# Issuing half of the x loads of a first phase from ScalarE's queue instead of SyncE's

## The chip, the cores and the metric

The kernel runs on one core of a Trainium2 chip. The metric is the device time of one execution in microseconds (us). The engines are called as in the profile: PE (TensorE's matmuls) and PEld (its weight loads), DVE (VectorE), ACT (ScalarE), POOL (GpSimd), SP (SyncE).

## What is computed

The input x is 8 images of 256 x 256 pixels with 64 channels, in float32. Two residual layers follow each other, each with a group normalisation ahead of it (32 groups of 2 channels, statistics over the whole image):

```
x = x + spectral(gn(x))      # rfft2, 64 x 32 low modes times complex 64x64 weights, irfft2
x = x + conv3x3(gn(x))       # 3x3, stride 1, padding 1, 64 -> 64 channels
```

## The kernel before

The kernel has a setup and three phases, each a block of instruction streams, one per engine, tied by semaphores that the code increments and waits on by hand. The first phase, `phase_a` (from L230), reads all of x once and makes two things of it: the 64 x 32 low Fourier modes of every image, and the sums of squares for the first normalisation. The second, `phase_m`, multiplies the modes by the weights. The third, `phase_b`, goes back to pixels, does the convolution and writes the output.

The change touches only the first phase. There an image is 16 chunks of 16 rows (`RC`, `CPI`), and a chunk is 1 MB of x, 128 partitions with 16 rows of 512 bytes each. The chunks live in a ring of 8 slots (`NX = 8`, tile `xt`, which the profile calls room). Chunks are numbered 0 to 15 in an image, and slot u holds chunks u and u + 8 of each image.

- **SP** issues the loads (L293). A chunk takes two DMAs of 512 KB, rows 0 to 7 and rows 8 to 15; each adds 16 to the slot's semaphore `x_in[u]`, and whoever reads the chunk waits for both. First all 8 slots are filled. Then a loop takes the slots in turn: it waits until the chunk in the slot has been transformed (`dft_done`, L300) and squared (`sq_done`, L301), and issues both halves of the chunk 8 places on.
- **PE** transforms each chunk along a row of pixels (L366, eight records a chunk in the trace). Between the chunks of one image it does the rest of the image before: four transforms over the rows (L324, behind chunks 1, 3, 6 and 9), four groups of transposes of the modes (L335, behind chunks 10 to 13), and behind chunk 15 two small matmuls for the sums (L345, L347), which wait until all modes have been evacuated (`xc_evac`). Then come 64 transposes of the image itself in 16 groups of four (L377), over four banks that ACT (even groups, L421) and DVE (odd groups, L514) evacuate in turn: the fifth group needs ACT's first evacuation.
- **ACT** squares each chunk (L414). The squares of chunk 2 and of five others go to GpSimd, which adds them up (L540, `POOL_ADDS`), the rest to DVE, which sums them (L447); ACT waits until the buffer that it will write has been read. Behind chunks 11 to 14 it evacuates the modes of the image before, `take_modes`, four activations each (L396). After chunk 15 it evacuates the even transposes (L421).
- **DVE** evacuates each transformed chunk (L505), sums squares, and evacuates the rest. **POOL** adds squares and stores the modes.

The loops over images 1 to 7 are loops on the chip (`Fori`), whose counters sit in registers; the first image is written out by itself, as it has no image before it. These lines of ACT set the order around the change:

```
for n in range(CPI):
    act.wait_ge(x_in[n % NX], (b * (CPI // NX) + n // NX) * 32 + 32)
    ...
    nc.scalar.activation(to, xt[:, n % NX, :, :].rearrange("p r e -> p (r e)"),
                         ACT.Square).then_inc(sq_done, 1)
    if not first and n - 1 in TURN_AT:
        take_modes(b - 1, TURN_AT.index(n - 1))
```

Of the kernel before, what the change touches and what calls it, by code (L numbers as in the profile page):

```python
# [34 lines left out]
B, H, W, C = 8, 256, 256, 64  # L35
# [5 lines left out]
RC = 16  # L41
CPI = H // RC
# [182 lines left out]
def weight_pairs(w_pair):  # L225

    return [w.rearrange("i o (m k) y -> m i o (k y)", k=2 * KC) for w in w_pair]


def phase_a(nc, x, w_pos, modes_x, ps, con, con_in, ident, ones, mean0, dev0, room, late, xs, xc, w_first, xs_in, xc_stored, xc_last):  # L230
# [6 lines left out]
    NX = 8  # L237
# [14 lines left out]
    x_v = x.rearrange("b (n r) (p j) c -> (b n) p r (j c)", r=RC, j=2)  # L252
    with ExitStack() as ctx:
        sb = lambda name, shape, dt=F32: ctx.enter_context(nc.sbuf_tensor(name, shape, dt))
        sem = lambda name: ctx.enter_context(nc.semaphore(name))
        xt = room[:, :].rearrange("p (u r e) -> p u r e", u=NX, r=RC)
# [11 lines left out]
        x_in = [sem(f"x_in{u}") for u in range(NX)]  # L268
        dft_done, dft_evac = sem("dft_done"), sem("dft_evac")
        sq_done, sq_summed, sq_pool_added = sem("sq_done"), sem("sq_summed"), sem("sq_pool_added")  # L270
# [12 lines left out]
        def late_free(eng):  # L283

            eng.wait_ge(turned, B * NTR + GIVEN)
            eng.wait_ge(sq_summed, B * NDS + GIVEN)
            eng.wait_ge(acc_summed, B + GIVEN)

        @block.sync
        def _(sync):  # L290
            def load(n, u):
                for half in (slice(0, RC // 2), slice(RC // 2, RC)):
                    sync.dma_start(xt[:, u, half, :], x_v[n][:, half]).then_inc(x_in[u], 16)  # L293

            for u in range(NX):
                load(u, u)
            with sync.Fori(0, NCH // NX - 1) as t:
                for u in range(NX):

                    sync.wait_ge(dft_done, t * NX + (u + 1))  # L300
                    sync.wait_ge(sq_done, t * NX + (u + 1))  # L301
                    load(t * NX + (u + NX), u)

            sync.wait_ge(dft_done, NCH)
            sync.wait_ge(sq_done, NCH)
            first = room[:, :].rearrange("p (o m) -> p o m", o=C)
            sync.dma_start(first[0:C, :, :], weight_pairs(w_pos)[0][0]).then_inc(w_first[0], 16)
            late_free(sync)
            second = late[:, :].rearrange("p (o m) -> p o m", o=C)
            sync.dma_start(second[0:C, :, :], weight_pairs(w_pos)[0][1]).then_inc(w_first[1], 16)  # L310
            sync.wait_ge(xc_ready, B + GIVEN)
            sync.dma_start(modes_x[B - 1], xc[:, :, :].rearrange("p k y -> p (k y)")).then_inc(xc_last, 16)
# [73 lines left out]
        @block.scalar  # L386
        def _(act):
            def take_modes(b, q, parities=(0, 1)):
                if q == 0:
                    act.wait_ge(xc_stored, b * 16 + 16)  # L390
                act.wait_ge(mode_turned, b * NKB + (q + 1) + GIVEN)

                bank = ps[:, 2 + q % 2, :].rearrange("p (y f k) -> p f k y", y=KB // 2, f=2)
                for f in range(2):
                    for e in parities:
                        last = nc.scalar.activation(xc[C * f:C * f + C, :, KB * q + e:KB * (q + 1):2],  # L396
                                                    bank[C * e:C * e + C, f, :, :], ACT.Copy)
                last.then_inc(xc_evac, 1)

            def image(b, first=False):  # L400
                for n in range(CPI):
                    act.wait_ge(x_in[n % NX], (b * (CPI // NX) + n // NX) * 32 + 32)
                    if n == FIRST:
                        act.wait_ge(acc_summed, b + GIVEN)
                        to = acc[:, :]
                    elif n in POOL_ADDS:
                        act.wait_ge(sq_pool_added, b * NPA + POOL_ADDS.index(n) + GIVEN)
                        to = sq[:, 2, :]
                    else:
                        k = DVE_SUMS.index(n)  # L410
                        if not first or k >= 2:
                            act.wait_ge(sq_summed, b * NDS + (k - 1) + GIVEN)
                        to = sq[:, k % 2, :]
                    nc.scalar.activation(to, xt[:, n % NX, :, :].rearrange("p r e -> p (r e)"),  # L414
                                         ACT.Square).then_inc(sq_done, 1)
                    if not first and n - 1 in TURN_AT:
                        take_modes(b - 1, TURN_AT.index(n - 1))
                act.wait_ge(hdft_done, b * NHG + GIVEN)
                for q in range(0, NTR, 2):
                    act.wait_ge(turned, b * NTR + (q + 1) + GIVEN)  # L420
                    nc.scalar.activation(gh[:, CB * q:CB * (q + 1), :].rearrange("p c k -> p (c k)"),  # L421
                                         ps[:, 2 + q % 4, :], ACT.Copy).then_inc(gh_even, 1)

            image(0, first=True)
            with act.Fori(1, B) as b:
                image(b)

            act.wait_ge(dft_done, NCH)
            act.wait_ge(sq_done, NCH)
            first = room[:, :].rearrange("p (o m) -> p o m", o=C)  # L430
            act.dma_start(first[C:P, :, :], weight_pairs(w_pos)[1][0]).then_inc(w_first[0], 16)
            for q in range(NKB):
                take_modes(B - 1, q, (0,))
            late_free(act)
            second = late[:, :].rearrange("p (o m) -> p o m", o=C)
            act.dma_start(second[C:P, :, :], weight_pairs(w_pos)[1][1]).then_inc(w_first[1], 16)
# [897 lines left out]
```

## Time and profile before

| what | us |
|---|---|
| median of 3 runs | 2805.29 |
| lowest and highest of them | 2802.89, 2806.02 |
| the profiled execution, its own time | 2804.17 |
| its span, first to last instruction | 2802.5 |
| first phase: first load issued, last transposes done | 15.8 to 481.2 |

The span is what the views of the trace cover; the profiled execution's own time is 1.7 us longer, and the median of the runs is 1.1 us above that. The first phase is about a sixth of the whole: image 0 streams from 20 to 69 us, its transposes end at 76.9, and from there each image takes 57.4 us, or 59.1 where the granted clock of TensorE falls for a moment. The clock is 0.972 over the span. Image 3 begins at 190.8, image 5 at 307.2, image 7 at 423.7 us.

### The profile page before, as it was taken

What the parts mean: (1) busy time and instruction counts of PE and PEld (TensorE: products, weight loads), DVE (VectorE), ACT (ScalarE), POOL (GpSimd) and SP (SyncE); (2) the same over time, 40 slices, a digit from 0 to 9 for tenths busy, and PEclk for the clock granted to TensorE, in tenths of its full rate; (3) what the DMA queues carried; (4) which work ended last, traced back from release to release, by engine and by line L of the source; (5) the groups of instructions that cost most, each with busy time, mean ns of one, the idle gap of its engine ahead of it and who ended that gap; (6) DMA issues with size and microseconds to landing.
All of it is one profiled execution on the core that took longest, in us unless ns stands there. A gap on an engine that the chain in (4) does not pass through costs nothing.

```text
span 2802.5 us, 78881 instructions
## 1 busy us (share of the span) xinstructions
PE 2572.3 (92%) x32683; PEld 2200.3 (79%) x32683; DVE 2438.0 (87%) x3757; ACT 1623.7 (58%) x2155; POOL 1094.2 (39%) x903
## 2 busy tenths in 40 slices
PE   5999998554489999999999999999999999999999
PEld 1434344344479999999999999999999999999998
DVE  5777777544289999999999999999999999999998
ACT  4766776111157566656756675666667566656654
POOL 3334433122124444444444444444344444444444
PEclk9999999788789999999999999999999999999999
DMA  9999996999745556555655655565555556545554
GB/s 278 331 340 308 315 316 184 297 347 353 223 107 144 137 139 163 143 133 135 161 145 128 159 144 129 144 159 145 128 152 151 136 138 152 152 122 144 129 152 114
DMA packets 1138273, 516.80 MB, mean 184 GB/s; under 512 B 540052, under 2 KB 1129876, under 8 KB 1135892
## 3 DMA queue, kind: packets, MB, share of 16 engines
q1 hardware_dynamic: 1095236, 438.59, 57.8%
q10 hardware_dynamic: 36480, 50.33, 5.9%
q0 software_dynamic: 6224, 23.07, 2.5%
q8 instruction: 253, 4.15, 0.6%
q14 instruction: 80, 0.66, 0.1%
HBM read 360.95 MB, written 150.99 MB: 183 GB/s over the span
## 4 chain that ended last, share of the span: by engine, by line
PE 46%; DVE 23%; issue 3%; ACT 1%; DVEq 0%; DMA 0%; ACTq 0%
PE ps L904 31%; DVE b_zl L1221 7%; PE ps L878 5%; PE ps L865 5%; DVE b_th L1205 3%; PE ps L848 3%; DVE b_ob L1235 2%; DVE b_vb L1216 2%; DVE b_ob L1236 2%; DVE b_ob L1240 2%; DVE b_vb L1217 2%; PE ps L816 1%; ACT b_zh L1031 0%; DVE b_wl L1180 0%; DMA b_om<-modes_o 0%
## 5 line engine op out<-in xcount | busy, mean ns | idle before, releaser
L1297 POOL TENSOR_TENSOR b_vb<-b_yb 128x512 f32<-128x512 f32 x512 | 529.1, 1056 | 1075.6 <-ACT b_yb L1021 1075.6
L1221 DVE SCALAR_TENSOR_TENSOR b_zl<-b_vb,b_sc,b_zh 128x1024 f16<-128x1024 f32 x512 | 659.2, 1315 | 23.1 <-ACT b_zh L1031 17.8
L904 PE MATMUL ps<-b_wh,b_zh 128*128 128x192 f16 (+2 forms) x6080 | 621.2, 238 | 7.1 <-DVE b_ob L1236 6.1
L1031 ACT ACTIVATE b_zh<-b_vb,b_sc 128x1024 f16<-128x1024 f32 x512 | 580.8, 1146 | 71.0 <-DVE b_vb L1217 64.3
L904 PE MATMUL ps<-b_wl,b_zh 128*128 128x192 f16 (+2 forms) x6080 | 618.2, 238 | 0.0
L904 PE MATMUL ps<-b_wh,b_zl 128*128 128x192 f16 (+2 forms) x6080 | 618.2, 238 | 0.0
L904 PEld LDWEIGHTS ps<-b_wh,b_zh 128*128 128x128 f16 x6080 | 494.2, 98 | 58.9 <-issue 19.2
L904 PEld LDWEIGHTS ps<-b_wh,b_zl 128*128 128x128 f16 x6080 | 495.0, 98 | 23.2
L904 PEld LDWEIGHTS ps<-b_wl,b_zh 128*128 128x128 f16 x6080 | 494.9, 98 | 23.2
L1021 ACT ACTIVATE b_yb<-ps 128x512 f32<-128x512 f32 x512 | 284.3, 609 | 376.3 <-PE ps L878 373.6
L1240 DVE SCALAR_TENSOR_TENSOR b_ob<-ps,b_sc,b_ob 128x512 f32<-128x512 f32 x512 | 382.5, 747 | 27.7 <-DVE b_ob L1236 1.4
L1305 POOL TENSOR_TENSOR b_m<-b_m,b_mrow 128x512 f32<-128x512 f32 x256 | 330.8, 1292 | 114.0 <-ACT b_m L1036 113.7
L1036 ACT ACTIVATE b_m<-ps,b_sc 128x512 f32<-128x512 f32 x256 | 176.0, 688 | 311.7 <-PE ps L904 284.9
L414 ACT ACTIVATE late<-room 128x2048 f32<-128x2048 f32 x128 | 242.3, 1909 | 108.9 <-DVE a_red L447 35.5
L878 PE MATMUL ps<-fi_hi,b_th 128*128 128x256 f32 x1024 | 275.5, 302 | 4.9 <-DVE b_th L1205 4.9
L865 PE MATMUL ps<-cst,b_xt 128*128 128x128 f32 x2048 | 275.8, 278 | 3.4 <-DVE b_vb L1217 3.4
L540 POOL TENSOR_TENSOR late<-late 128x2048 f32<-128x2048 f32 x40 | 182.0, 4551 | 210.7 <-ACT late L414 210.7
L366 PE MATMUL ps<-room,cst 128*64 128x512 f32 x1024 | 239.3, 605 | 22.4 <-DMA room<-x 22.4
L878 PE MATMUL ps<-fi_lo,b_th 128*128 128x256 f32 x1024 | 252.6, 280 | 0.0
L865 PEld LDWEIGHTS ps<-cst,b_xt 128*128 128x128 f32 x2048 | 220.8, 141 | 4.1 <-issue 2.3
L1217 DVE TENSOR_TENSOR b_vb<-b_yb,ps 128x256 f32<-128x256 f32 x512 | 211.4, 413 | 0.0
L1216 DVE TENSOR_TENSOR b_vb<-b_yb,ps 128x256 f32<-128x256 f32 x512 | 209.6, 409 | 1.8 <-ACT b_yb L1021 1.3
(155 smaller groups left out, 2938.8 us busy)
## 6 DMA issues: line engine op xcount, KB each, us to landing
room<-x SPq DMA_DIRECT2D x256, 512.0 KB, 5.7
b_xt<-x SPq DMA_DIRECT2D x256, 512.0 KB, 6.0
out<-b_ob SPq DMA_DIRECT2D x256, 512.0 KB
room<-L_conv_w_pos_r SPq DMA_DIRECT2D x2, 4096.0 KB, 29.6
room<-L_conv_w_pos_i ACTq DMA_DIRECT2D x2, 4096.0 KB, 36.9
late<-L_conv_w_pos_r SPq DMA_DIRECT2D x2, 4096.0 KB, 35.9
late<-L_conv_w_pos_i ACTq DMA_DIRECT2D x2, 4096.0 KB, 35.2
modes_o<-m_o POOLq DMA_DIRECT2D x64, 128.0 KB, 5.7
```

Source lines behind the costliest of these rows:

```text
L414: nc.scalar.activation(to, xt[:, n % NX, :, :].rearrange("p r e -> p (r e)"), ACT.Square).then_inc(sq_done, 1)
L865: nc.tensor.matmul(ps[:, bank, k * W + jj * P:k * W + (jj + 1) * P], xt[:, m % XU, j, r:r + 2, :].rearrange("p r c -> p (r c)"), ident, is ...
L878: last = nc.tensor.matmul(ps[:, bank, k * W:(k + 1) * W], th[:, r:r + 2, :].rearrange("p r c -> p (r c)"), f[:, :], start=False, stop=(f i ...
L904: last = nc.tensor.matmul(ps[:, CV + i, (row + q0) * C:(row + q1) * C], z[:, pair % RING, part, :], w[:, part, q0:q1, :].rearrange("p q o ...
L1021: nc.scalar.activation(yb[:, g % 2, :, 1:1 + W], ps[:, Y0 + g % 2, :].rearrange("p (k w) -> p k w", k=2), ACT.Copy).then_inc(y_evac, 1)
L1031: nc.scalar.activation(z_slot(zh, g), v_slot(g), ACT.Copy, scale=of("rstd", g // NY)).then_inc(z_hi, 1)
L1216: v.tensor_tensor(vb[:, g % 4, :, 2, :], even, odd, ALU.add)
L1217: v.tensor_tensor(vb[:, g % 4, :, 3, :], even, odd, ALU.subtract).then_inc(v_sum, 1)
L1221: v.scalar_tensor_tensor(z_slot(zl, g), v_slot(g), of("rstd", g // NY), z_slot(zh, g), ALU.mult, ALU.subtract).then_inc(z_lo, 1)
L1240: v.scalar_tensor_tensor(side, bank, scale, side, ALU.mult, ALU.add).then_inc(out_evac, 1)
L1297: nc.gpsimd.tensor_tensor(vb[:, g % 4, :, 0:2, :], cols[:, :, :, 0:PH], cols[:, :, :, 1:1 + PH], ALU.subtract)\
L1305: nc.gpsimd.tensor_tensor(rows, rows, mrow[k // NB % 2][:, :].unsqueeze(1).broadcast_to([P, RB, C]), ALU.add)\
```

## The change

SP keeps the first eight rows of every chunk. ACT issues the other eight on its own queue: the eight slots' second halves before its first image, and behind the square of every chunk the second half of the chunk eight places on, after it has waited for that square (`sq_done`) and for TensorE's transform of the same chunk (`dft_done`). The last image is written out by itself, since behind its chunks 8 to 15 there is nothing left to load.

```diff
@@ SyncE @@
             def load(n, u):
-                for half in (slice(0, RC // 2), slice(RC // 2, RC)):
-                    sync.dma_start(xt[:, u, half, :], x_v[n][:, half]).then_inc(x_in[u], 16)
+                sync.dma_start(xt[:, u, 0:RC // 2, :], x_v[n][:, 0:RC // 2]).then_inc(x_in[u], 16)
@@ ScalarE @@
-            def image(b, first=False):
+            def load_rest(n, u):
+
+                act.dma_start(xt[:, u, RC // 2:RC, :], x_v[n][:, RC // 2:RC]).then_inc(x_in[u], 16)
+
+            def image(b, first=False, last=False):
...
                     nc.scalar.activation(to, xt[:, n % NX, :, :].rearrange("p r e -> p (r e)"),
                                          ACT.Square).then_inc(sq_done, 1)
+                    if not last or n + NX < CPI:
+                        act.wait_ge(sq_done, b * CPI + (n + 1))
+                        act.wait_ge(dft_done, b * CPI + (n + 1))
+                        load_rest(b * CPI + (n + NX), n % NX)
                     if not first and n - 1 in TURN_AT:
                         take_modes(b - 1, TURN_AT.index(n - 1))
...
+            for u in range(NX):
+                load_rest(u, u)
             image(0, first=True)
-            with act.Fori(1, B) as b:
+            with act.Fori(1, B - 1) as b:
                 image(b)
+            image(B - 1, last=True)
```

## Rows read from the trace of the kernel before

**Rows 1.** Page: the span, and the costliest group of the first phase's transforms.

```profile
span 2802.5 us, 78881 instructions
...
L366 PE MATMUL ps<-room,cst 128*64 128x512 f32 x1024 | 239.3, 605 | 22.4 <-DMA room<-x 22.4
```

**Rows 2.** Windows: one in image 0, one that is image 5.

```profile
core 0: us, PE busy (x) PEld busy (x) DVE busy (x) ACT busy (x) POOL busy (x), PEclk, DMA share, GB/s
20.00:68.00 48.00, 32.29 (x126) 8.36 (x128) 29.16 (x24) 29.75 (x16) 20.34 (x5) 1.00 1.15 346
307.20:364.60 57.40, 53.60 (x245) 23.30 (x244) 44.25 (x49) 41.03 (x41) 23.33 (x6) 1.00 1.02 311
```

**Rows 3.** Timeline of ACT in image 0: start us, us, work [idle before].

```profile
33.69 1.91 ACT L414 ACTIVATE late<-room 128x2048 f32<-128x2048 f32 x1 [1.57 <-DMA room<-x]
...
48.77 1.91 ACT L414 ACTIVATE late<-room 128x2048 f32<-128x2048 f32 x1 [1.14 <-DMA room<-x]
```

**Rows 4.** Timeline of PE in image 3.

```profile
227.83 1.94 PE L366 MATMUL ps<-room,cst 128*64 128x512 f32 x8
...
240.25 0.38 PE L345 MATMUL ps<-ones,a_red 128*128 128x1 f32 x2 [1.41 <-ACT a_xc L396]
...
241.05 8.85 PE L377 MATMUL ps<-cst,late 128*128 128x128 f32 x64 [0.19 <-DVE late L505]
```

**Rows 5.** Timeline of ACT in image 3.

```profile
227.94 1.57 ACT L396 ACTIVATE a_xc<-ps 64x256 f32<-64x256 f32 x4 [1.73 <-PE ps L335]
...
238.55 1.57 ACT L396 ACTIVATE a_xc<-ps 64x256 f32<-64x256 f32 x4
240.15 1.91 ACT L414 ACTIVATE late<-room 128x2048 f32<-128x2048 f32 x1
242.20 0.60 ACT L421 ACTIVATE a_gh<-ps 128x512 f32<-128x512 f32 x1
```

**Rows 6.** What PE's L345 waited for, whole phase: us, times.

```profile
  ACT a_xc L396: 9.9, 7
```

**Rows 7.** Timeline of SP's queue in image 3: the issues of one chunk.

```profile
193.06 0.37 SPq L293 DMA_DIRECT2D room<-x  x1
193.63 0.44 SPq L293 DMA_DIRECT2D room<-x  x1
```

**Rows 8.** SP's x issues, all, and those from 190 to 450 us: ns min/median/max.

```profile
L293 SPq DMA_DIRECT2D room<-x x256: 372/1088/3417, 15.8 to 450.6; - x128
L293 SPq DMA_DIRECT2D room<-x x142: 372/438/1707, 193.1 to 447.0; - x142
```

**Rows 9.** Timelines of SP and ACT in the third phase; ACT's sixteen such issues.

```profile
1078.32 1.73 SPq L789 DMA_DIRECT2D b_xt<-x  x1
1078.56 0.46 ACTq L954 DMA_DIRECT2D b_om<-modes_o  x1
L954 ACTq DMA_DIRECT2D b_om<-modes_o x16: 457/462/620, 758.2 to 2342.6; - x16
```

**Rows 10.** Timeline of PE: the transposes of image 0.

```profile
69.67 7.21 PE L377 MATMUL ps<-cst,late 128*128 128x128 f32 x64 [0.79 <-DVE late L505]
```

**Rows 11.** Timeline of SP's first issues, and the landing of that at 19.58.

```profile
19.58 1.46 SPq L293 DMA_DIRECT2D room<-x  x1
DMA to landing us min/median/max: 6.0/6.0/6.0
24.23 1.45 SPq L293 DMA_DIRECT2D room<-x  x1
```

**Rows 12.** Timelines of SP and ACT, first weight loads; landing of SP's.

```profile
475.09 0.59 SPq L307 DMA_DIRECT2D room<-L_conv_w_pos_r  x1
DMA to landing us min/median/max: 27.4/27.4/27.4
481.01 0.66 ACTq L431 DMA_DIRECT2D room<-L_conv_w_pos_i  x1
```

**Rows 13.** Windows: a stretch of the second phase.

```profile
560.00:600.00 40.00, 19.12 (x644) 17.80 (x643) 14.79 (x14) 5.99 (x10) 7.26 (x13) 0.76 1.08 367
```

## The prediction

> **What bounds the kernel now.** I read the page first: the first phase multiplies every chunk of x on TensorE (L366), and over the whole program these matmuls wait 22.4 us for x and for nothing else of note [rows 1]. The windows then split the phase. In image 0 (20 to 68 us) PE is busy 32.3 of 48 us while the DMA engines move 346 GB/s at a share above one: that stretch is bound by the stream. In a later image (307.2 to 364.6) PE is busy 53.6 of 57.4 us and the stream falls to 311 GB/s [rows 2]. So image 0 pays for x, and the seven images behind it pay for TensorE and for what holds it.
>
> In image 0 ACT squares a chunk as soon as it lands: the squares of chunks 4 and 9 start at 33.69 and 48.77, so a chunk comes every 15.08 / 5 = 3.02 us [rows 3].
>
> What holds TensorE later is seen in the two timelines of image 3. PE does chunk 11's transform from 227.83 to 229.77; its last wait before the 64 transposes is the sums at L345, which stood 1.41 us on ACT's a_xc and started at 240.25 [rows 4]. ACT explains it: its first mode evacuation starts at 227.94, and from there to the end of the fourth, at 238.55 + 1.57 = 240.12, squares and evacuations follow each other with no listed gap; the square of chunk 15 ends at 242.06 and the first evacuation of the transposes comes at 242.20 [rows 5]. ScalarE is busy only 41.0 of 57.4 us [rows 2], but in this stretch it is the end of the chain. The wait occurs in each of the seven images, 9.9 us together [rows 6]. An average share hides this.
>
> **The change part by part.**
> *SP loses 128 issues.* Gain nothing where SP itself waits for slots. In image 3 an issue on an empty queue takes 0.37 us, and the second of the pair starts 193.63 - 193.06 - 0.37 = 0.20 us behind it [rows 7]; the pair costs under 1.1 us of the 3.6 us that a chunk has there, on an engine with no other work.
>
> *ACT gains 128 issues, each behind two waits: for its own square, and for TensorE's transform of the chunk.* The trace has no x issue on ACT. Bounds: 0.37 us, if the register steps cost nothing, and the median over all SP issues, 1.09 us, which is an issue on a full queue [rows 8], plus 0.2 us of registers on either side, 1.47 in all. I take an empty queue (SP's median from image 3 on is 0.44 [rows 8]): 0.4 + 2 x 0.2 = 0.8 us from the end of the square or transform to ACT's next work. Can SP's issue, released by the same event, hold ACT's back? In the third phase ACT issued at 1078.56 inside an SP issue that ran from 1078.32 for 1.73 us, and took 0.46 us, its median over sixteen (0.462) [rows 9]. So no. The Trainium skill ("Perfetto Trace Analysis", section on HWDGE DMA instructions) says that the descriptor generator is shared by the two issuing sequencers and locked while one uses it; that row disagrees, though its transfer has few descriptors, so the lock stays a rival below.
>
> *Images 1 to 6, per image.* Up to chunk 10 ACT mostly waits for GpSimd's or DVE's buffers, and the issues fall there. Behind chunk 11 they no longer do. The load for chunk 11's slot stands ahead of the first mode evacuation, and needs its transform, done at 229.77: the evacuation starts at 229.77 + 0.8 = 230.57, not 227.94, +2.63. The next three squares each have an issue behind them, 0.77 each net of the 0.03 us gap that was there, +2.31. The fourth evacuation ends 4.94 later, and so do the sums and the first transposes, which ran from 241.05. Behind chunk 15's square, now ending at 247.00, stands one more issue; ACT's first evacuation ends at 247.00 + 0.8 + 0.6 = 248.40. TensorE needs that bank for its fifth group of four, at 241.05 + 4.94 + 4 x 0.45 = 247.79 (a group took 7.21 / 16 = 0.45 in image 0 [rows 10]), so +0.61. Sum 5.55, times six images 33.3 us. Queued behind the waiting ACT: squares, so DVE's sums and GpSimd's adds; they end before the fourth evacuation and add nothing.
>
> *Image 7* issues only behind chunks 0 to 7, whose delay is gone by the first mode evacuation: 0.
>
> *Image 0.* ACT's eight first issues stand ahead of its first square. On SP the issue at 19.58 landed 6.0 us later, at 25.6; the issue three places on, from 24.23 for 1.45 us, ended at 25.68 [rows 11]. So a queue holds an issue until the third-last one has landed. ACT's queue is its own: its 4 MB weight load at 481.01 was taken in 0.66 us while SP's 4 MB, issued at 475.09, was 27.4 us in flight [rows 12]. ACT's eighth issue then ends when chunk 4 lands, 33.7, and the first square starts at 33.9. From there the stream still sets 3.02 us a chunk: the sixteenth square runs from 33.9 + 45.3 = 79.2 to 81.1, the first evacuation of the transposes ends at 81.1 + 0.8 + 0.6 = 82.5, and twelve groups of 0.45 us follow: 87.9. They ended at 69.67 + 7.21 = 76.88 [rows 10]: +11.0. Bounds: 0, if the queue takes all eight at 0.4 us (done before the first chunk has landed); 15.6, if both queues share one limit, when the last issue ends with the thirteenth of sixteen halves, 4.6 us later. With the ring full at 88 us the later loads come well ahead of use.
>
> *The stream itself.* Bound from below: two queues in the next phase reached 367 GB/s [rows 13], which would shorten 48 us by 48 x (1 - 346/367) = 2.7. The Trainium skill ("DMA: Bandwidth & Descriptors", section "Issuing engines are not separate DMA queues") says that issuing from several engines saves only sequencer time, as all run on the same 16 DMA engines; by it this term is 0. I take 0, since those weights come in longer pieces.
>
> Sum: 33.3 + 11.0 = +44.3 us on the profiled execution's 2804.2, 2848.5. The median of the runs is 2805.3, 1.1 above it, so I say 2850.
>
> **The rivals.**
> *Shared lock or full queue (18%).* ACT's issue waits out SP's: 0.8 becomes 1.2, giving 3.03 + 3 x 1.17 + 1.01 = 7.55 an image, 45.3, with 15.6 in image 0: 2866. With 1.47 per issue it is 3.30 + 3 x 1.44 + 1.28 = 8.9 an image, 53.4 + 15.6: 2874. For it: SP's issues at 1.09 median. Against it: [rows 9, 12]. The skill's lock would act here as this first case.
> *The prologue is free (13%).* ACT's queue swallows the eight issues, as it did the weights: 33.3 alone, 2839. Issues at 0.4 as well: 2.23 + 3 x 0.37 + 0.2 = 3.55 an image, 21.3: 2827.
> *Not slower (8%).* The issues vanish into ACT's idle time, 57.4 - 41.0 = 16.4 us an image against 16 x 0.8 = 12.8, and image 0 gains up to 2.7: 2803. It is decided between the transform of chunk 11 and the fourth evacuation: if that evacuation ends no later than 240.12, nothing moves. Against it, ACT has no gap there. More than 2.7, up to the 22.4 us of waiting for x, would need a far faster stream.
> *The change doesn't act:* none, as an in-order ACT must pass both waits.
>
> **How the numbers follow.** My forecast has 61%. About 0.2% (5.6 us) is what a measurement can tell from no change here. Not slower splits into 5% within and 3% faster; slower has 92%. The range leaves out that and the far ends of the full queue: 2826 (prologue free and cheap issues) to 2875.
>
> **What would show it.** Right: ACT's queue row with 128 issues of about 0.4 us outside image 0; first square near 34 us; image periods of 57.4 growing to about 63; L345 waiting about 6 us for a_xc instead of 1.4; image 7 unchanged. Wrong: a first square near 21 us, or fourth evacuations that end where they did, or images that grow though that wait does not.

## The result, and the profile after

The changed kernel takes 2856.3 us, the median of 4 runs (2855.3 to 2858.7), against 2804.1 before (now the median of four): a ratio of 1.0186, 95% interval [1.0174, 1.0198], so it is slower by 52 us. 2850 had been predicted, with a range of 2826 to 2875. Its profiled execution took 2855.3 us, with a span of 2853.8, which is 51.3 above the span of before [rows 1].

The page shows the halves on two queues, and what the squares on ScalarE and the transforms on TensorE now wait for:

```profile
span 2853.8 us, 78939 instructions
...
L417 ACT ACTIVATE late<-room 128x2048 f32<-128x2048 f32 x128 | 244.6, 1912 | 120.4 <-PE ps L365 33.2
...
L365 PE MATMUL ps<-room,cst 128*64 128x512 f32 x1024 | 241.4, 611 | 24.9 <-DVE late L515 14.9
...
room<-x SPq DMA_DIRECT2D x128, 512.0 KB, 5.8
room<-x ACTq DMA_DIRECT2D x128, 512.0 KB, 5.4
```

The squares take what they took. What ends the idle time ahead of them is now first of all TensorE's transform (L365), a wait that did not exist; and the transforms stand longest on DVE (L515), whose own sums wait 21.3 us for the squares; for x they wait 10.0 us, against 22.4 in [rows 1].

**Image 0.** The timeline of ACT from its first instruction:

```profile
15.80 18.40 ACTq L401 DMA_DIRECT2D room<-x  x8
34.24 1.28 ACT L417 ACT_TABLE_LOAD   x1 [34.24 <-issue]
35.53 1.91 ACT L417 ACTIVATE late<-room 128x2048 f32<-128x2048 f32 x1
...
57.56 0.83 ACTq L401 DMA_DIRECT2D room<-x  x1
58.49 1.91 ACT L417 ACTIVATE late<-room 128x2048 f32<-128x2048 f32 x1 [0.96 <-PE ps L365]
60.44 0.84 ACTq L401 DMA_DIRECT2D room<-x  x1
61.38 1.91 ACT L417 ACTIVATE late<-room 128x2048 f32<-128x2048 f32 x1 [0.97 <-ACT late L417]
```

The eight first issues hold ACT until 34.20, and then comes the load of its function table, 1.28 us, which before had been over long before the first chunk landed. The first square is at 35.53. Behind it nearly every square carries an issue of 0.7 to 1.4 us, 0.86 in the middle. The first transforms of image 1 start at 88.72 instead of 76.80: +11.9.

**Images 1 to 6.** Image 3 begins at 217.14. First PE, then ACT, in the stretch that [rows 4, 5] show of before:

```profile
254.19 1.94 PE L365 MATMUL ps<-room,cst 128*64 128x512 f32 x8
...
271.59 0.58 PE L344 MATMUL ps<-ones,a_red 128*128 128x1 f32 x2 [4.36 <-ACT a_xc L395]
...
272.46 9.49 PE L376 MATMUL ps<-cst,late 128*128 128x128 f32 x64
281.88 1.51 PE L365 MATMUL ps<-room,cst 128*64 128x512 f32 x6
```

```profile
256.38 0.43 ACTq L401 DMA_DIRECT2D room<-x  x1
257.02 1.60 ACT L395 ACTIVATE a_xc<-ps 64x256 f32<-64x256 f32 x4 [1.61 <-PE ps L334]
258.64 1.91 ACT L417 ACTIVATE late<-room 128x2048 f32<-128x2048 f32 x1
260.73 0.45 ACTq L401 DMA_DIRECT2D room<-x  x1
261.29 1.58 ACT L395 ACTIVATE a_xc<-ps 64x256 f32<-64x256 f32 x4 [0.74 <-ACT late L417]
...
269.91 1.55 ACT L395 ACTIVATE a_xc<-ps 64x256 f32<-64x256 f32 x4 [0.74 <-ACT late L417]
271.49 1.91 ACT L417 ACTIVATE late<-room 128x2048 f32<-128x2048 f32 x1
273.57 0.46 ACTq L401 DMA_DIRECT2D room<-x  x1
274.20 0.60 ACT L428 ACTIVATE a_gh<-ps 128x512 f32<-128x512 f32 x1 [0.80 <-PE ps L376]
```

Set against the image's start, the transform of chunk 11 ends where it did: 254.19 + 1.94 - 217.14 = 38.99, and 229.77 - 190.77 = 39.00 before. The first evacuation follows 0.89 us behind, with the issue between them. The fourth ends at 271.46, 54.32 into the image; before it was 240.12 - 190.77 = 49.35. That is +4.97, where +4.94 had been worked out. TensorE's wait at the sums grows from 1.41 to 4.36 us (another 1.76 us is waited for ACT ahead of the last transposes of the modes). Then comes what had not been foreseen: the 64 transposes take 9.49 us, where an undisturbed group took 7.21 [rows 10]. The windows view of that stretch, with the columns of [rows 2], has the reason in the granted clock, the third number from the end:

```profile
270.00:282.00 12.00, 10.41 (x70) 10.25 (x72) 4.85 (x8) 7.97 (x13) 3.85 (x1) 0.72 0.60 176
```

A mean of 0.72 says that the clock stood at its low level, 1.2 of 2.4 GHz, for part of the stretch (called a dip below), behind TensorE's 4.36 us of idle time; the clock falls in the same place of each of images 1 to 6, whose transposes take 9.2 to 9.6 us. Before, it fell there in two of the seven images, image 3 among them, whose transposes took 8.85 [rows 4].

Image 3 takes 281.88 - 217.14 = 64.74 us, 7.3 more than an image of before without a dip. Images 1 to 6 together take 387.6 us against 346.9, image 7 is as before and the two later phases are 1.3 us shorter: 11.9 + 40.7 - 1.3 = 51.3.

Of the runs below, one of e7's four was disturbed (2862 us; with it the ratio comes out at 1.0115 and its interval wide, while the two medians give 1.0072), one of e8's ten was too (3835 us, left out of its ratio), and the traced execution of e5 took 2825.0 us, 6.5 above its median.

### The profile page after: what moved, and what is told of

The parts are those of the page before. It is cut to its first block, busy times and chain, and to the rows that moved or that the text cites. A ratio compares the mean times of both kernels' runs of the same rounds, so it can differ in the third digit from the quotient of the medians.

```text
span 2853.8 us, 78939 instructions
## 1 busy us (share of the span) xinstructions
PE 2586.6 (91%) x32683; PEld 2215.0 (78%) x32683; DVE 2438.1 (85%) x3757; ACT 1625.3 (57%) x2155; POOL 1093.0 (38%) x903
## 4 chain that ended last, share of the span: by engine, by line
PE 45%; DVE 22%; issue 3%; ACT 1%; DVEq 0%; DMA 0%; ACTq 0%
PE ps L914 31%; DVE b_zl L1231 7%; PE ps L888 5%; PE ps L875 5%; DVE b_th L1215 3%; PE ps L858 2%; DVE b_ob L1245 2%; DVE b_vb L1226 2%; DVE b_ob L1246 2%; DVE b_ob L1250 2%; DVE b_vb L1227 2%; PE ps L826 1%; ACT b_zh L1041 0%; DVE b_wl L1190 0%; DMA b_om<-modes_o 0%
## 5 line engine op out<-in xcount | busy, mean ns | idle before, releaser
L1041 ACT ACTIVATE b_zh<-b_vb,b_sc 128x1024 f16<-128x1024 f32 x512 | 580.6, 1146 | 71.2 <-DVE b_vb L1227 64.8
L365 PE MATMUL ps<-room,cst 128*64 128x512 f32 x1024 | 241.4, 611 | 24.9 <-DVE late L515 14.9
```

The lines of the kernel that those rows point to most:

```text
L1041: nc.scalar.activation(z_slot(zh, g), v_slot(g), ACT.Copy, scale=of("rstd", g // NY)).then_inc(z_hi, 1)
```

## The experiments

Two theories stood against each other. The serial theory: transfers are no slower, but ScalarE runs its program in order, so waits and issues stand ahead of squares and evacuations. Its rival: two queues disturb the stream of x. To these came the clock. All nine kernels were also timed against the kernel before on the same chip:

| run | median us | ratio to before, 95% |
|---|---|---|
| e1_sp_prologue | 2852.4 | 1.0169 [1.0153, 1.0186] |
| e2_act_prologue | 2808.7 | 1.0012 [1.0002, 1.0021] |
| e3_two_late | 2811.3 | 1.0021 [1.0011, 1.0030] |
| e4_fill | 2847.2 | 1.0149 [1.0132, 1.0166] |
| e5_act_to_10 | 2818.5 | 1.0050 [1.0033, 1.0067] |
| e6_act_from_11 | 2853.4 | 1.0171 [1.0154, 1.0188] |
| e7_wait_only | 2824.0 | 1.0115 [1.0044, 1.0187] |
| e8_from_image_1 | 2805.5 | 1.0002 [0.9992, 1.0011] |
| e9_before_fill | 2799.4 | 0.9984 [0.9975, 0.9993] |

### e1 and e2: the prologue and the loop, each alone

e1 gives the eight first second halves back to SyncE; e2 leaves ScalarE these eight alone:

```diff
 e1, SyncE:    for u in range(NX):
                   load(u, u)
+                  load_rest(u, u)
 e1, ScalarE: -for u in range(NX):
              -    load_rest(u, u)
 e2, SyncE:        load(t * NX + (u + NX), u)
+                  sync.dma_start(xt[:, u, RC // 2:RC, :], x_v[t * NX + (u + NX)][:, RC // 2:RC]).then_inc(x_in[u], 16)
 e2, ScalarE: -    the two waits and load_rest behind each square
```

> SyncE issues both halves of the first eight chunks; ScalarE issues second halves only behind its squares. Serial theory (ScalarE stands in its own program order): the first square is back at about 21 us instead of 35.5, image 0's transposes end near 77 instead of 88.8, and the time falls from 2856 to about 2844. Rival (two queues disturb the stream of image 0, whoever fills the ring first): image 0 still ends 8 us or more late, and the time stays at 2852 or above.

> The other part alone: ScalarE issues the eight second halves of the prologue, SyncE everything behind them. Serial theory: the first square starts near 35.5 us, image 0 ends about 12 us late, images 1 to 7 run as before with 57.4 us, in all about 2816. Rival (the stream on two queues is what costs): image 0 ends on time once SyncE has the stream to itself, about 2804 to 2808.

Both missed. In e1 the first square is back at 21.62, but image 1 starts at 83.60, 6.8 us late instead of 0; 2852.4 is what the rival had said, though 6.8 falls short of its 8. The timeline of ACT, and then the view of one line for an issue of ACT and one of SP (ns min/median/max, when issued, and the time to landing), tell why:

```profile
25.42 0.45 ACTq L405 DMA_DIRECT2D room<-x  x1
...
38.18 1.91 ACT L421 ACTIVATE late<-room 128x2048 f32<-128x2048 f32 x1 [3.98 <-DMA room<-x]
```

```profile
L405 ACTq DMA_DIRECT2D room<-x x1: 445/445/445, 25.4 to 25.4; - x1
...
DMA to landing us min/median/max: 5.6/5.6/5.6
...
L295 SPq DMA_DIRECT2D room<-x x1: 2860/2860/2860, 27.8 to 27.8; - x1
...
DMA to landing us min/median/max: 10.4/10.4/10.4
```

The half that ACT issued at 25.42, for chunk 8, landed 5.6 us later, at 31.0. The half of chunk 4 that SP issued at 27.8 took 10.4 us, to 38.2, and chunk 4's square waited 3.98 us for it; before, that square started at 33.69 [rows 3]. SP's queue still held the rest of the first eight chunks when ACT's queue began to be served beside it. The bytes come no faster (346 GB/s from 20 to 60 us, as in [rows 2]), but those needed later overtake those needed first. So in image 0 the rival is right about order, if not about rate.

In e2, image 1 starts at 82.14, +5.3 and not +12. First ACT, then PE:

```profile
34.31 1.28 ACT L418 ACT_TABLE_LOAD   x1 [34.31 <-issue]
35.60 10.92 ACT L418 ACTIVATE late<-room 128x2048 f32<-128x2048 f32 x6
```

```profile
72.22 10.00 PE L377 MATMUL ps<-cst,late 128*128 128x128 f32 x64 [3.49 <-DVE late L512]
```

The first square is as late, but six squares follow in 10.92 us, 1.8 apart, since their chunks lie in the ring; by chunk 15 most of the delay is made good: the transposes start at 72.22, 2.55 us late. The other 2.8 are the clock again: behind 3.49 us of idle time the 64 transposes take 10.00 us, at a granted clock of 0.70 (71 to 82.2 us). It takes the issues behind the squares to keep ACT back. Alone, the two parts cost 5.3 and 6.8 us; together 11.9. The sum fits, though in the changed kernel the two queues fill the ring side by side, and the order of e1 doesn't arise, so the fit may be chance.

### e3: the same 128 issues, two chunks later

```diff
-                    if not last or n + NX < CPI:
-                        act.wait_ge(sq_done, b * CPI + (n + 1))
-                        act.wait_ge(dft_done, b * CPI + (n + 1))
-                        load_rest(b * CPI + (n + NX), n % NX)
+                    if not (first and n < 2) and not (last and n - 2 + NX >= CPI):
+                        act.wait_ge(sq_done, b * CPI + (n - 1))
+                        act.wait_ge(dft_done, b * CPI + (n - 1))
+                        load_rest(b * CPI + (n - 2 + NX), (n - 2) % NX)
```

> ScalarE issues the same 128 halves, but behind the square of a chunk the load for the slot of the chunk two places back, whose square and transform are long done. Theory that the waits cost (for the square just issued, and for TensorE's transform): the issue runs beside the square, images 1 to 6 return to about 57.4 us, L345 waits about 1.4 us again, and only the prologue's 12 us stay: about 2816. Rival (the issue itself costs ScalarE its 0.45 us, wherever it stands): the fourth mode evacuation still ends about 1.5 us late, images take 59 to 60 us, about 2826 to 2832.

ACT and PE at the end of image 3, which runs from 197.00 to 254.41, 57.4 us:

```profile
237.70 1.57 ACT L395 ACTIVATE a_xc<-ps 64x256 f32<-64x256 f32 x4
239.16 0.38 ACTq L401 DMA_DIRECT2D room<-x  x1
239.30 1.91 ACT L417 ACTIVATE late<-room 128x2048 f32<-128x2048 f32 x1
241.23 0.38 ACT L395 ACTIVATE a_xc<-ps 64x256 f32<-64x256 f32 x1
241.44 0.47 ACTq L401 DMA_DIRECT2D room<-x  x1
241.62 1.19 ACT L395 ACTIVATE a_xc<-ps 64x256 f32<-64x256 f32 x3
```

```profile
246.48 0.38 PE L344 MATMUL ps<-ones,a_red 128*128 128x1 f32 x2 [1.41 <-ACT a_xc L395]
...
247.27 7.21 PE L376 MATMUL ps<-cst,late 128*128 128x128 f32 x64 [0.19 <-DVE late L515]
```

The issue at 239.16 runs while an evacuation ends and the next square starts; that at 241.44 runs inside an evacuation. Activations follow each other 0.02 us apart, the sums wait 1.41 us as in [rows 4], the transposes take 7.21. The rival of this run is rejected: behind image 0 an issue costs ScalarE nothing when its waits have long been met.

In image 0 it is not free. The second half of chunk 21 is issued there by these lines, first in the changed kernel, then in e3:

```profile
75.77 0.86 ACTq L401 DMA_DIRECT2D room<-x  x1
```

```profile
74.09 2.80 ACTq L401 DMA_DIRECT2D room<-x  x1
```

e3 starts it 1.7 us earlier, and yet it ends 0.3 us later, at 76.9 instead of 76.6. From 43.6 us on the issues of image 0 end 3.0 us apart on average in both kernels, the pace at which the halves of x land. In e1 and e5, where SyncE fills the ring and ScalarE's queue holds less, ScalarE's issues of image 0 take 0.37 to 0.45 us. So it is ScalarE's own full queue that stretches them, and a square that comes next waits too (1.20 us at 71.09). Of the 6.2 us that are left in image 0 of e3, the prologue and the table alone cost 5.3, as e2 shows.

### e4: TensorE kept busy ahead of the sums

```diff
+                else:
+                    for _ in range(4):
+                        nc.tensor.matmul(ps[:, 5, :], fh[:, 0, 0, :], fh[:, :, :, :].rearrange("p g f k -> p (g f k)"),
+                                         start=True, stop=True)
                 pe.wait_ge(xc_evac, b * NKB + (NKB + 2))
```

> The changed kernel with four extra matmuls on constants, 3.7 us, on TensorE ahead of the wait at the sums, into a bank that is free there; their result is unused. Clock theory (TensorE's idle time at the sums lowers the granted clock, and the transposes behind it run at the low level): the clock is 1.0 through the transposes, these take about 7.8 us instead of 9.5, and the time falls by 6 x 1.7 = 10 us to about 2846. Rival (the transposes are slow because ScalarE evacuates late): 9.5 us and 2856 stay.

PE at the end of image 3, and the window, with the columns of [rows 2]:

```profile
265.00 3.70 PE L344 MATMUL ps<-cst 128*128 128x512 f32 x8
269.45 0.38 PE L348 MATMUL ps<-ones,a_red 128*128 128x1 f32 x2 [0.75 <-ACT a_xc L399]
...
269.91 1.95 PE L380 MATMUL ps<-cst,late 128*128 128x128 f32 x16
272.72 5.46 PE L380 MATMUL ps<-cst,late 128*128 128x128 f32 x48 [0.86 <-ACT a_gh L432]
```

```profile
268.00:279.00 11.00, 9.39 (x74) 7.74 (x74) 5.63 (x9) 8.50 (x14) 3.69 (x1) 1.00 0.66 191
```

The sums come no earlier in the image (54.46 us into it), but the clock stays at 1.00, the transposes take 8.26 us in all, and images 2 to 6 take 63.1. Work that nobody uses made the kernel 9 us faster. The 8.26 still hold 0.86 us of waiting for ACT's late evacuation, where 0.61 had been worked out.

### e5 and e6: which chunks carry the cost

```diff
 ScalarE:
-                    if not last or n + NX < CPI:
+                    if (not last or n + NX < CPI) and n <= 10:    # e6: n > 10
 SyncE: the whole prologue, and both halves behind the other chunks
```

> ScalarE issues second halves behind chunks 0 to 10 of an image only; SyncE issues all the rest, and the whole prologue. Serial theory (only what stands behind chunk 11 and later reaches TensorE): images 1 to 6 take 57.4 to 59 us (the square of chunk 11 ends some 3 us later than before, which moves the first mode evacuation by about 1 us), image 0 is some 5 to 7 us late because SyncE's queue and ScalarE's then land out of order as in e1, in all 2815 to 2825. Rival (every issue behind its square costs the same): 11 of 16 issues cost 11/16 of 44 us, in all 2835 or above.

> The complement: ScalarE issues behind chunks 11 to 15 only. Serial theory: the fourth mode evacuation ends 54.3 us after the image's start as in the changed kernel, images 1 to 6 take 64 to 65 us, in all 2845 to 2852. Rival (every issue costs the same): 5/16 of 44 us, about 2820.

Both fall to the serial theory, though e6 lies 1.4 us above its range. e6, with five of sixteen issues, keeps all of the cost in images 1 to 6 (64.8 us each on average); e5, with eleven, has images of 58.4 to 61.4, more than the 59 expected at most, since the clock falls there as well. In image 3, PE waits at the sums 4.30 us in e6 and 2.42 in e5; the second takes a clock dip too:

```profile
269.81 0.58 PE L354 MATMUL ps<-ones,a_red 128*128 128x1 f32 x2 [4.30 <-ACT a_xc L405]
...
270.69 9.77 PE L386 MATMUL ps<-cst,late 128*128 128x128 f32 x64
```

```profile
253.03 0.38 PE L354 MATMUL ps<-ones,a_red 128*128 128x1 f32 x2 [2.42 <-ACT a_xc L405]
...
253.50 8.85 PE L386 MATMUL ps<-cst,late 128*128 128x128 f32 x64
```

Image 0 is 8.5 us late in e5 and 9.2 in e6: the two queues land out of order there too, and the transposes take 8.9 and 9.6 us instead of 7.21.

### e7: the waits without the issues

```diff
 ScalarE:
                         act.wait_ge(sq_done, b * CPI + (n + 1))
                         act.wait_ge(dft_done, b * CPI + (n + 1))
-                        load_rest(b * CPI + (n + NX), n % NX)
 SyncE: both halves of every chunk
```

> ScalarE waits for its own square and for the transform behind every square as in the changed kernel, but issues nothing; SyncE issues all halves, in the order of before. Theory that the waits carry the larger part: the first mode evacuation starts right behind the transform of chunk 11, about 39.1 us after the image's start instead of 37.2, each of the next three squares costs 0.2 to 0.3 us, the fourth evacuation ends about 2.7 us late (against 5.0 with the issues), the clock falls at the sums as before a longer wait, images of 60 to 62 us, image 0 on time: 2822 to 2832. Rival (the issues carry it all, the waits nothing): 57.4 us and 2805.

Image 3 begins at 198.60. Its first and fourth evacuation:

```profile
237.87 1.60 ACT L400 ACTIVATE a_xc<-ps 64x256 f32<-64x256 f32 x4 [2.11 <-PE ps L370]
...
248.77 1.57 ACT L400 ACTIVATE a_xc<-ps 64x256 f32<-64x256 f32 x4
```

The first starts 39.27 into the image, the fourth ends at 51.74, +2.39 against before and about half of the 4.97. So of the delay at the sums the waits carry 2.4 us and the issues, which stand behind them with no activation left to run beside, the other 2.6. Image 0 is 0.4 us late. The time, 2824, lies where the theory had it.

### e8 and e9: what is left, and a faster kernel

e8 is e3 with SyncE issuing both halves in image 0. e9 is the kernel before, with one of the four matmuls of e4 in its 1.4 us at the sums.

> ScalarE issues only from image 1 on, each half behind the square two chunks later as in e3; SyncE fills and refills the ring in image 0 in its own order. Theory: nothing is left of the cost, image 0 ends near 77 us and the images take 57.4: 2803 to 2807, no change against the kernel before. Rival (any use of the second queue beside the first costs): 2810 or above. If the second queue has a gain of its own, it would show here as less than 2800.

> The kernel before with one extra matmul on constants (0.9 us) on TensorE in the 1.4 us that it idles at the sums of images 1 to 7; its result is unused. Clock theory: the idle stretch there is what lets the granted clock fall in two of the seven images; filled, every image takes 57.4 us and every group of 64 transposes 7.2 us, 3.3 us in all: about 2801, a ratio of 0.9988. Rival (the dips come from elsewhere): no change, 2804.

e8 is the kernel before to within 0.1%: 106 halves on a second queue, none of them in image 0, neither cost nor give anything. e9 is the only version faster than both. PE in its image 3:

```profile
238.96 1.12 PE L344 MATMUL ps<-cst 128*128 128x512 f32 x2
240.46 0.38 PE L348 MATMUL ps<-ones,a_red 128*128 128x1 f32 x2 [0.38 <-ACT a_xc L399]
...
241.23 7.21 PE L380 MATMUL ps<-cst,late 128*128 128x128 f32 x64 [0.17 <-DVE late L508]
```

Images 2 to 6 take 57.41 us each, and no dip is left in the loop of the first phase. The loop ends 3.1 us earlier for it. Between the medians lie 5.5 us, and the ratio's interval stands for 2 to 7 us. In the profiled executions the other 2.2 us lie behind the first phase, where nothing was changed and where the traced executions of this case differ by more than that anyway (2317.9 to 2324.1 us from the first phase's end): only the 3.1 can be put down to the matmul.

## Why the prediction was right, and where it was not

- **What bounds each stretch: right.** Image 0 paid for ScalarE's late start and the issues behind its squares, the later images for the fourth evacuation, image 7 nothing.
- **Images 1 to 6, +5.55 each: right up to the transposes, then short.** The 0.8 us behind chunk 11 measured 0.89, the fourth evacuation came +4.97 late (worked out: +4.94), and ACT's late evacuation cost 0.86 (0.61). With the clock held up in e4 an image takes 63.1 - 57.4 = 5.7 us more. The missing term is the clock: TensorE's longer idle time at the sums cost 64.74 - 63.10 = 1.6 us in image 3 and 9.6 in the six images, of which two dips of before, 3.3, are to be taken off. The Trainium skill ("TensorE: Matmul & The Clock Gate", section "HAM oscillation") says that idle gaps send the array back to the low clock, so that what follows starts slow; e4 and e9 show it here, in both kernels. The 8.85 us stood in [rows 4], beside 7.21 in [rows 10], and the sum passed over it. Of the sign "L345 waiting about 6 us" only 4.36 stand at L345, as 1.76 us of the same delay are met ahead of the last transposes of the modes.
- **Image 0, +11.0: the size right (11.9), the steps half wrong, and the size in part luck.** A queue did hold the eight issues until chunk 4 had landed (34.2 against 33.7). The table load of 1.28 us behind them was missed; the first square came 1.6 us later than worked out. The step "from there the stream still sets 3.02 us a chunk" has the pace nearly right (2.95 us from square to square) and the reason wrong: the data lay ready (chunk 15 had landed at 67.4, its square started at 79.71), and e2 shows squares catching up at 1.8 us each. It was the issue behind each square that kept the pace, 0.86 us long there instead of the 0.4 of an empty queue; e1 and e3 show that ScalarE's full queue stretched it. So the stream did set the pace, but through the queue, and the prediction had counted on an empty one there. The late first square (+1.6) and the slightly quicker pace (-1.1 over fifteen squares) nearly cancel.
- **The price of an issue on ACT, 0.4 us: right** outside image 0 (0.45 in the middle, at most 0.48). SP's issue hardly held it: at 154.81 ACT issued, 0.46 us, and at 154.84 SP, 0.37 us, on full-sized halves of x. In e3 ACT's issues behind image 0 take 0.38 us in the middle where none of SP's runs beside them and 0.47 where one does, so the two cost each other under 0.1 us. The Trainium skill ("Perfetto Trace Analysis", section "DMA Instruction — HWDGE (DVE, Sync)") says that the descriptor generator is locked for one sequencer at a time; a wait for the whole of the other's issue, as the rival had it, does not show here.
- **The stream, 0: right in rate.** The window from 20 to 78 us moves 346 GB/s, as in [rows 2]. The Trainium skill ("DMA: Bandwidth & Descriptors", section "Issuing engines are not separate DMA queues") says that DMAs run on the same 16 DMA engines whichever engine issues them; the trace agrees. What was missed is order: e1 shows a second queue overtaking the first.

The median came 6 us above the forecast, about what the clock (9.6 - 3.3 = 6.3) adds.

## What to carry to other kernels

In these runs a DMA issue was free on ScalarE when its waits had long been met and its queue had room, since it ran beside an activation; on a full queue it took up to 2.8 us, and behind a wait for ScalarE's own last result the engine stood through result, wait and issue. So release a slot some steps late, if the ring has depth to spare. Look for the stretch where the engine runs without gaps, not at its mean share, and price TensorE's new idle time together with the clock that it loses behind it.

## What the runs showed that had not been expected

- The granted clock fell behind 1.4 us of idle time ahead of the sums in two of seven images, and behind 4.4 us in all six. One unused matmul of 1.1 us there makes the whole kernel faster: 0.9984 [0.9975, 0.9993].
- Two queues share the DMA engines without regard to which bytes are needed first: while SP was still issuing the sixteen halves of the first eight chunks, a half issued by ACT landed in 5.6 us and one issued by SP 2.3 us later took 10.4.
- An issue on a full queue ends when the queue has room, however early it starts (0.86 us in the changed kernel, 2.80 in e3 for the same half of x).
- ScalarE's table load (1.28 us) waits behind DMA issues written ahead of the first activation.
